# Local attention on one core: eight exponentials per tile, each with its maximum as bias and its own sum

**Profile.** The page is one execution under the profiler, slowest core; times in us unless marked ns, Lnnn a source line. Parts: engine busy times, 40 slices in busy tenths (PEclk is TensorE's granted clock), DMA queues, the critical chain, the costliest instruction groups (busy, mean ns, idle before and its releaser), DMA issues. The chain is left out here.

```text
span 3241.8 us, 75581 instructions
## 1 busy us (share of the span) xinstructions
PE 2502.2 (77%) x29047; PEld 1699.1 (52%) x29047; DVE 2410.8 (74%) x5041; ACT 1616.2 (50%) x2712; POOL 1629.8 (50%) x1354
## 2 busy tenths in 40 slices
PE   3555547666665877779994899999797799999798
PEld 2444435444443555556662566666543466666543
DVE  5999978999996999835543778888454788888455
ACT  3555536444442666636663455555342455555443
POOL 3555535544433666635653666666211566666311
PEclk9877768888876998879997999999898899999999
DMA  3000000000000000000000000000000000000001
GB/s 100 11 10 10 8 11 26 11 15 10 11 1 18 12 14 10 5 17 15 18 8 18 1 2 0 0 0 2 9 0 17 1 2 0 0 0 1 9 20 32
DMA packets 31442, 36.70 MB, mean 11 GB/s; under 512 B 10368, under 2 KB 19968, under 8 KB 31104
## 3 DMA queue, kind: packets, MB, share of 16 engines
q1 hardware_dynamic: 31232, 33.80, 3.6%
HBM read 29.60 MB, written 4.19 MB: 10 GB/s over the span
## 5 line engine op out<-in xcount | busy, mean ns | idle before, releaser
L569 POOL TENSOR_TENSOR A_pr<-A_pr,A_rec 128x2048 f32<-128x2048 f32 x96 | 347.4, 3619 | 543.2 <-DVE A_rec L723 543.2
L863 PE MATMUL PS<-ident,A_pr 128*128 128x128 f32 x1536 | 283.3, 346 | 233.1 <-POOL A_pr L569 214.7
L863 PEld LDWEIGHTS PS<-ident,A_pr 128*128 128x128 f32 x1536 | 239.6, 182 | 249.4 <-POOL A_pr L569 231.7
L815 ACT ACTIVATE A_pr<-A_pr 128x2048 f32<-128x2048 f32 x96 | 183.6, 1912 | 329.2 <-DVE A_pr L680 328.5
L1547 POOL TENSOR_TENSOR wa_qk<-wa_qk,wa_tb 128x1024 f32<-128x1024 f32 x128 | 302.2, 2361 | 49.6 <-DVE wa_tb L1618 49.2
L1542 POOL TENSOR_TENSOR wa_qk<-wa_qk,wa_y 128x1024 f32<-128x1024 f32 x128 | 243.6, 1903 | 160.3 <-DVE wa_y L1570 160.3
L1721 PE MATMUL PS<-wa_wqkv,hT 128*128 128x512 f32 x512 | 263.2, 639 | 69.7 <-ACT hT L1665 35.6
L1531 POOL TENSOR_TENSOR h<-h,wa_rden 128x512 f32<-128x512 f32 x128 | 133.5, 1043 | 223.4 <-DVE wa_rden L1604 223.4
L678 DVE TENSOR_REDUCE A_mx<-PS 128x32 f32<-128x2048 f32 x96 | 216.7, 2257 | 32.9 <-PE PS L916 32.0
L721 DVE TENSOR_REDUCE A_sums<-A_pr 128x32 f32<-128x2048 f32 x96 | 218.4, 2275 | 6.0 <-ACT A_pr L815 5.8
L680 DVE TENSOR_TENSOR A_pr<-PS,A_mx 128x2048 f32<-128x2048 f32 x96 | 220.0, 2291 | 3.3
(11 more groups left out here) (269 smaller groups left out, 6267.7 us busy)
## 6 DMA issues: line engine op xcount, KB each, us to landing
A_cg<-ctx_t SPq DMA_DIRECT2D x48, 256.0 KB, 2.7
dl_cg<-ctx_t SPq DMA_DIRECT2D x16, 256.0 KB, 2.7
y_rows<-gf_xo SPq DMA_DIRECT2D x16, 256.0 KB, 2.3
A_mraw<-mask_batch SPq DMA_DIRECT2D x16, 128.0 KB, 2.2
early<-weights SPq DMA_DIRECT2D x1, 1860.0 KB, 18.7
wa_wqkv<-weights SPq DMA_DIRECT2D x2, 768.0 KB, 4.2
gf_w<-weights SPq DMA_DIRECT2D x2, 341.0 KB, 3.0
early<-weights SPq DMA_DIRECT2D x1, 530.0 KB, 4.0
```

What stands on the lines that cost most here:

```text
L569: nc.gpsimd.tensor_tensor(q, q, rec[n % 2][:, :].unsqueeze(2).to_broadcast([P, 32, SEQ]), ALU.mult).then_inc(sa["pn"], 1)
L815: nc.scalar.activation(pr[n % 2][:, :], pr[n % 2][:, :], ACT.Exp, scale=score_scale).then_inc(sa["exp"], 1)
L863: op = nc.tensor.transpose(PTP[:, c * P:(c + 1) * P], pr[k % 2][:, :].rearrange("p (r t m c) -> p r t m c", r=Q4, t=2, m=2)[:, pair // 2, ...
```

**Old kernel.**

- median of 3 runs: 3244.59 us (3243.31 to 3245.75)
- profiled execution, its own time: 3243.62 us
- its span in the profile: 3241.8 us
- PE busy: 2502.2 us (77%)
- PE weight loads: 1699.1 us (52%)
- DVE busy: 2410.8 us (74%)
- ACT busy: 1616.2 us (50%), 2712 instructions
- POOL busy: 1629.8 us (50%)
- mean granted clock of PE: 0.899
- exponential L1637 (ACT): 128 times, mean 628 ns, 128x512
- subtraction L1589 (DVE): 128x512, 691 ns between 1930 and 2450 us
- maximum L1587 (DVE): 128x512 to 128x8, 681 ns there
- sum L1599 (DVE): 128x512 to 128x8, 684 ns there

**Computes.**

```python
q = l2norm(q) * qs
k = l2norm(k) * ksc
q, k = rotary_xpos(q, k)
...
sim = jnp.einsum('bhwid,bhwjd->bhwij', bq, bk)
...
sim = jnp.where(mask, -jnp.finfo(sim.dtype).max, sim)
attn = jax.nn.softmax(sim, axis=-1)
out = jnp.einsum('bhwij,bhwjd->bhwid', attn, bv)
```

**Change tried.** Before, VectorE reduces the maximum of each head, subtracts it from the scores in PSUM and writes SBUF, ScalarE takes one exponential over all 512 columns in place, and VectorE sums it per head. After, VectorE reduces the negated maximum, and ScalarE takes one exponential for each of the eight heads, straight from the scores in PSUM, with that head's negated maximum as bias and the sum written by the instruction itself. The next tile's scores wait for the exponentials. `nmx` and `den` have two buffers each, and two waits are added for them.

```diff
                             S = SC.rearrange("p (n k) -> p n k", k=SEQ)
                             if tile_exists(i, n):
                                 dve.wait_ge(wa["sc"], uv(i, n))
-                                nc.vector.tensor_reduce(mx[:, :], S, op=ALU.max, axis=AX).then_inc(wa["mx"], 1)
-                                dve.wait_ge(wa["mx"], uv(i, n))
-                                nc.vector.tensor_tensor(pr[n % 4], S, mx[:, :].unsqueeze(2).to_broadcast([P, 8, SEQ]),
-                                                        ALU.subtract).then_inc(wa["sub"], 1)
+                                if tile_exists(i, n - 2):
+                                    dve.wait_ge(wa["exp"], uv(i, n - 2))
+                                nc.vector.tensor_reduce(nmx[n % 2][:, :], S, op=ALU.max, axis=AX, negate=True
+                                                        ).then_inc(wa["mx"], 1)
...
                                 dve.wait_ge(wa["exp"], uv(i, n))
-                                nc.vector.tensor_reduce(den[:, :], pr[n % 4], op=ALU.add, axis=AX).then_inc(wa["den"], 1)
                                 roots(2)
...
-                                dve.wait_ge(wa["den"], uv(i, n))
-                                nc.vector.reciprocal(rden[n % 2][:, :], den[:, :]).then_inc(wa["rden"], 1)
+                                nc.vector.reciprocal(rden[n % 2][:, :], den[n % 2][:, :]).then_inc(wa["rden"], 1)
...
                             if tile_exists(i, n):
-                                act.wait_ge(wa["sub"], uv(i, n))
-                                nc.scalar.activation(pr[n % 4], pr[n % 4], ACT.Exp).then_inc(wa["exp"], 1)
+                                act.wait_ge(wa["mx"], uv(i, n))
+                                if tile_exists(i, n - 2):
+                                    act.wait_ge(wa["rden"], uv(i, n - 2))
+                                S = SC.rearrange("p (n k) -> p n k", k=SEQ)
+                                for hh in range(8):
+                                    op = nc.scalar.activation(pr[n % 4][:, hh, :], S[:, hh, :], ACT.Exp,
+                                                              bias=nmx[n % 2][:, hh:hh + 1],
+                                                              accum_out=den[n % 2][:, hh:hh + 1])
+                                op.then_inc(wa["exp"], 1)
...
                             if tile_exists(i, n - 1):
-                                pe.wait_ge(wa["sub"], uv(i, n - 1))
+                                pe.wait_ge(wa["exp"], uv(i, n - 1))
```

More of the change, by code:

```diff
@@ L1442, in window_attention @@
                 "tab", "sh", "shr", "shl", "hTp", "hT", "qk", "pv", "sq", "va", "n2", "rot", "sum", "nw", "qkn", "qkTp", "qkT",
-                "sc", "mx", "sub", "exp", "den", "rden", "pn", "pTp", "pT", "av", "o", "y", "Y")}
+                "sc", "mx", "exp", "rden", "pn", "pTp", "pT", "av", "o", "y", "Y")}
             lanes = range(LANES)
@@ L1466, in window_attention @@
                 pT = sb("pT", [P, 4, P])
-                mx, den = sb("mx", [P, 8]), sb("den", [P, 8])
+                nmx, den = ([sb(f"{n}{l}", [P, 8]) for l in lanes] for n in ("nmx", "den"))
                 rden = [sb(f"rden{l}", [P, 8]) for l in lanes]
```

**Predicted.** TensorE, busy 93.32 us of 100, was taken to set the pace in the two local attention stages. A delay of 1.65 us in each of 128 tiles, 211 us, plus 30 us for clock gave 3485 us, range 3330 to 3640.

**Outcome.** The kernel now needs 8.2% more time.

The changed kernel takes 3508.94 us, the median of 4 runs (3507.61 to 3510.98), beside 3243.95 us for the kernel before: a ratio of 1.0817 with a 95% interval of 1.0798 to 1.0835, or 265 us more.

A forecast was written before the change was run, and what follows sets the result against it.

The forecast's parts named there:

- The scores stand second in TensorE's fixed order: Local attention stages: the next tile's scores follow the query and key matmuls and would wait for all eight exponentials.
- the work taken from VectorE is off the path: VectorE in each tile: a subtraction and a sum, about 0.7 us each, leave without shortening the path.
- The eight exponentials take 2.85 us: ScalarE in each tile: eight of 305 ns are 2.44 us, plus an estimated 0.05 us each for writing the sum.
- 1.2 us of the exponentials' time is free: Mean of four tiles before the next mask matmul: 0.76 us, 2.15 us where query matmuls wait for hT, 0.95 us for two.
- 1.65 us a tile, 211 us: Scores on TensorE start 2.85 - 1.2 = 1.65 us later in each tile; 128 tiles make 211 us.
- A lower clock, 30 us as an estimate: TensorE with more idle time may lose clock, for which 30 us were added.

**Why the prediction was right, and where it was not.**

The prediction was 3485 us (3330 to 3640), and the kernel took 3508.94 us, 265 us more than before where 241 us were forecast. **The main cause is that TensorE's next scores wait for ScalarE's eight exponentials, since these read the only score bank.** With the subtraction into SBUF put back and the eight exponentials with their sums kept, the kernel took 3257 us: 250 of the 265 us hang on who holds that bank, and at most 15 us on the place of the eight in ScalarE's order. That they read PSUM isn't the cost: with one exponential over all heads in their place, reading the same bank for 0.69 us, the kernel took 3254 us. TensorE's idle time before the scores went from 16.9 to 203.5 us by the change, and was 16.5 us with the subtraction put back.

Point by point:

- *The scores stand second in TensorE's fixed order, nothing behind them catches up, and the work taken from VectorE is off the path.* Right, with the sizes below. VectorE's busy time in a stretch of 100 us fell from 80.31 to 51.81 us and bought nothing. Even with one exponential for all heads, reading PSUM, VectorE without its subtraction left the kernel at 3254 us, not below the 3242 us that the kernel before took on the same chip.
- *The eight exponentials take 2.85 us: 305 ns each from two rows, and 0.05 us each for the sum, an estimate without a row.* Too long in total, and wrong in its parts. They took 2.47 us. An activation of 64 columns from PSUM with a bias column (one value for each partition) lasts 337 ns, but successive ones overlap: without sums eight ended in 1.75 us, 0.2 us apart. The sum is a second instruction on ScalarE, a read of the accumulator, which brings the pace to 0.29 us. So what I added eight whole durations for cost less, and what I gave 0.05 us cost about 0.09 us a head. Taking the sums off ScalarE alone gave 3385 us, 124 us less. By the Trainium skill, "ScalarE: Activation LUTs", section "What ACT_TABLE_LOAD costs", an activation with a pointer bias takes about 280 ns plus 0.833 ns per column, 333 ns here by estimate, and back-to-back ones overlap by about 93 ns. The 337 ns agree; the pace of 0.2 us is shorter than the 0.24 us that the overlap would leave, and the measurement decides.
- *1.2 us of the exponentials' time is free, on average over four steps.* Too much. Free is the time from the exponential's start to the mask matmul of the next scores in the kernel before. For the step with the copy of hs it was read as 0.76 us, rightly, and the step grew by 1.78 us, as 2.47 us for the eight, plus 0.06 us to TensorE's start, minus 0.76 us says. For the two plain steps, those without an extra copy on ScalarE, I had guessed 0.95 us; the trace has 0.40 and 0.60 us, and the mean of the four steps is 0.98 us. The plain steps grew by 1.94 us. The run with one exponential of 0.69 us says much the same: its plain steps grew by 0.14 us.
- *1.65 us a tile, 211 us.* The steps of a tile, from one mask matmul to the next, grew by 1.54 us on average where the clock was at its upper level, 197 us over 128 tiles. That it came so near is in part luck: 0.4 us too much of work stood against 0.2 us too much of free time and the 0.06 us to TensorE's start, which the sum left out. The first alone is worth some 49 us over 128 tiles, the second some 29 us.
- *A lower clock, 30 us as an estimate.* Right in kind, somewhat small. Before, the middle of the stage had a granted clock of 1.00, with TensorE busy 93 us of 100; with 1.6 to 1.8 us of idle time in three steps of four and TensorE busy 81 us, it was 0.93 to 0.98, and some steps took 10.75 for 9.50 us. With one f32 matmul whose result nobody uses put into the wait in three steps of four, the clock was 1.00 again there and the kernel 44 us faster, 3464.70 us. With seven bf16 ones it took 3499.07 us, as long steps with TensorE waiting for "issue" cost some 46 us of what was gained. That unused work speeds up this kernel by 44 us agrees with the Trainium skill, "TensorE: Matmul & The Clock Gate", section "Part 1: The HAM clock gate", by which the throttle is the resting state and the engine's own activity releases it.
- *The rest.* About 25 us of the 265 are in neither the 197 us nor the 44 us. They lie at the end of each stage, where the sum of average steps counts too low: the last three steps took 5.8 us before and 10.4 to 10.8 us after, and the last five together grew by 20 us, where five average ones would have grown by 8. In these steps the idle time before the scores grew from 1.21 to 3.49 us, and the granted clock was 0.74 for 0.95, so both causes are in it. This was read from the traces, no run isolates it.

**What to carry to other kernels.**

Read the free time in every kind of step before guessing it: the two plain steps, half of all, stood in the trace with 0.40 and 0.60 us. When a change lets a slow reader take its input straight from PSUM, ask first who waits to write that bank, and price the hold by that engine's order, not by the busy time saved elsewhere. A copy out of a single bank, here 0.7 us on VectorE, can be worth more than the instruction it costs. Splitting one activation into eight is priced by pace, the time from start to start, and not by duration. A sum that the activation writes itself was one more instruction on ScalarE here, 0.09 us a head.

**What the runs showed of the hardware.**

- The exponential with its own sum is two instructions in the trace, an activation and a read of the accumulator (231 ns, 191 ns where the exponential has no bias and reads SBUF). A pair of 64 columns comes every 0.29 us with a bias from PSUM, every 0.24 us without one from SBUF; without the read, with the bias, every 0.20 us.
- TensorE's clock fell in some steps although TensorE was busy for most of each, 7.49 us in one step of 9.51 us. With 1.77 us of idle time before the scores, steps of 10.75 us stood among steps of 9.50 us. With 0.91 us of it behind one unused matmul, and with the sums taken off ScalarE, the middle of the stage had no such step.
- Seven unused bf16 matmuls in three tiles of four are, with their weight loads, 84 extra TensorE instructions in eight tiles. They brought 219 instruction packets for 144, and in the first stage four steps of 15.3 to 16.4 us, with an idle time that no wait explains ("issue", 3.72 us in one). With one f32 matmul in their place, 24 extra instructions, there were 145 packets and no such step. That TensorE waited for its instructions to be loaded is likely by this and wasn't tested further.
